# Fixed row regions per expert, and routing by groups of 512 tokens, in a chain of six token blocks on one core

**Profiler page.** The page is one execution under the profiler, slowest core; times in us unless marked ns, Lnnn a source line. Parts: engine busy times, 40 slices in busy tenths (PEclk is TensorE's granted clock), DMA queues, the critical chain, the costliest instruction groups (busy, mean ns, idle before and its releaser), DMA issues.

```text
span 1089.1 us, 13666 instructions
## 1 busy us (share of the span) xinstructions
PE 817.3 (75%) x3674; PEld 548.9 (50%) x3675; DVE 468.4 (43%) x1388; ACT 370.8 (34%) x1012; POOL 360.9 (33%) x378
## 2 busy tenths in 40 slices
PE   5966999918988948999637459962699968349990
PEld 2333777703553426777413238851477743228870
DVE  4712222347565603222276522227566664622224
ACT  3200133335534100333242015534365533005552
POOL 0371133350000660233341735545000000754555
PEclk9987999967998979999859669995799989759995
DMA  8931133150000121332290234424000000234438
GB/s 292 313 143 63 44 107 107 64 174 1 1 0 1 65 90 39 92 107 92 89 346 15 92 121 155 151 94 136 1 1 1 1 0 1 79 124 142 148 109 241
DMA packets 79775, 104.54 MB, mean 96 GB/s; under 512 B 10422, under 2 KB 68150, under 8 KB 79158
## 3 DMA queue, kind: packets, MB, share of 16 engines
q1 hardware_dynamic: 65318, 64.51, 19.2%
q0 software_dynamic: 14400, 39.34, 10.2%
HBM read 56.23 MB, written 47.58 MB: 95 GB/s over the span
## 4 chain that ended last, share of the span: by engine, by line
PE 67%; DVE 10%; issue 9%; ACT 5%; DMA 4%; SPq 3%; another core or an unknown queue 1%; POOL 1%; DVEq 0%; ACTq 0%
PE bank L804 16%; PE bank L823 10%; PE bank L717 8%; PE bank L728 6%; PE bank L860 4%; PE bank L779 3%; PE bank L704 3%; PE bank L911 3%; PE bank L813 2%; DMA XT<-f_result_rows 2%; PE bank L685 2%; SPq L393 2%; ACT XT L472 2%; PE bank L945 2%; PE bank L972 2%
## 5 line engine op out<-in xcount | busy, mean ns | idle before, releaser
L413 POOL DMA_INDIRECT f_result_rows<-arena x172 | 165.4, 962 | 289.2 <-ACT arena L524 266.3
L413 POOL DMA_INDIRECT slot_rows<-XN,slots x128 | 139.2, 1088 | 314.4 <-DVE slots L1146 276.6
L804 PE MATMUL bank<-w,arena 128*128 x688 | 203.3, 417 | 6.6 <-issue 4.7
L1243 DVE COPY arena<-bank 88x128 f32<-88x128 f32 (+1 forms) x250 | 65.2, 285 | 242.8 <-PE bank L813 221.5
L804 PEld LDWEIGHTS bank<-w,arena 128*128 128x128 f32 x688 | 129.0, 190 | 40.7 <-issue 11.3
L823 PE MATMUL bank<-w,arena 88*128 (+1 forms) x500 | 136.5, 381 | 0.0
L728 PE MATMUL bank<-f_s,arena 128*128 128x256 f32 (+1 forms) x256 | 76.8, 455 | 70.7 <-DVE X L1201 45.2
L685 PE MATMUL bank<-ident,XN 128*128 128x128 f32 x192 | 41.1, 331 | 111.8 <-DVE XN L1064 96.6
L717 PE MATMUL bank<-XT,f_s 128*128 128x512 f32 (+1 forms) x256 | 119.0, 621 | 7.0 <-issue 4.5
L728 PEld LDWEIGHTS bank<-f_s,arena 128*128 128x128 f32 (+1 forms) x256 | 55.1, 225 | 93.3 <-DVE X L1201 50.4
L511 ACT ACTIVATE arena<-bank 128x256 f32<-128x256 f32 x172 | 65.7, 384 | 102.8 <-PE bank L779 102.6
(11 more groups left out here) (133 smaller groups left out, 1048.3 us busy)
## 6 DMA issues: line engine op xcount, KB each, us to landing
arena<-slot_rows SPq DMA_DIRECT2D x172, 128.0 KB
XN<-f_result_rows SPq DMA_DIRECT2D x16, 512.0 KB, 5.9
XT<-f_result_rows SPq DMA_DIRECT2D x32, 256.0 KB, 6.3
slot_rows<-zeros SPq DMA_DIRECT2D x1, 6016.0 KB, 20.3
w<-in_f_w SPq DMA_DIRECT2D x1, 4096.0 KB, 14.7
w<-in_f_w SPq DMA_DIRECT2D x1, 2816.0 KB
f_result_rows<-arena POOLq DMA_INDIRECT x172
X<-in_x SPq DMA_DIRECT2D x4, 512.0 KB, 4.7
```

Source lines behind the costliest of these rows:

```text
L413: pool.indirect_dma_start(out=dst, out_offset=bass.IndirectOffsetOnAxis(ap=idx, axis=0), in_=src, in_offset=None).then_inc(done.sem, 16)
L804: last = pe.matmul(bank[2 + q % 2][:, 0:2 * m.H], xsT[q % 2][:, k, :], L["w13"][:, k, bass.ds(e, 1), :], start=(k == 0), stop=(k == KD - 1))
L1243: last = dve.tensor_copy(hT[q % 2][0:kp, k, :], bank[4 + q % 2][0:kp, k * P:(k + 1) * P])
```

**Timings so far.**

| | us |
|---|---|
| time, median of 3 runs | 1089.42 (1088.62 to 1091.84) |
| the profiled execution: its own time | 1090.9 |
| its span in the trace | 1089.1 |
| TensorE matmuls busy | 817.3 (75%) |
| VectorE busy | 468.4 (43%) |
| ScalarE busy | 370.8 (34%) |
| GpSimd busy | 360.9 (33%) |

**Task.**

```python
def moe(x):                       # x is layernormed, (T, 256)
    scores = sigmoid(x @ gate_w)
    _, idx = top_k(scores + bias, 2)
    w = take(scores, idx); w = w / sum(w)
    y = sum over the two chosen e of w_e * (silu(x @ W1[e]) * (x @ W3[e])) @ W2[e]
    return y + (silu(x @ s1) * (x @ s3)) @ s2

x = x + 0.5 * moe_f0(layernorm(x))
x = x + hgrn(layernorm(x))        # gated linear recurrence over 256 steps
x = x + 0.5 * moe_f0(layernorm(x))
x = x + 0.5 * moe_f1(layernorm(x))
x = x + attention(layernorm(x))   # 8 sequences of 256, 4 heads
x = x + 0.5 * moe_f1(layernorm(x))
```

**Patch.**

- Each expert has a fixed region of 2176 slot rows in DRAM (16 regions). A group's tokens have their places as soon as that group and those ahead of it are counted, by a count carried from group to group; a second set of packed slots is worked out later for the map of the result rows. The 6 MB of zeros written to the slot rows at the start go away; instead each mixture writes 128 rows of zeros behind each expert's last row. The first row of every tile is read from a register.
- Routing goes by groups of 512 tokens: choice, positions and 8 scatters a group, between which the shared products of f0 are interleaved; the tiles begin only after all shared products and the map of slots, as before.
- Transposes go in pairs to one PSUM bank with one copy by ScalarE; the normalisation moves to ScalarE (all tiles in f1 and attention, two of four in f0); the roots of the layernorm are taken a group at a time, between the copies. The logits are four products of 128 columns side by side in the array's columns.
- A token's second results go to a buffer of their own (Y2) in one DMA a group instead of two to XT, and both weighted adds are on VectorE, a group at a time; the weights are worked out behind the tiles.
- The attention's loop over pairs of sequences is unrolled, its copy of XT by GpSimd is dropped, and the output bias is added on GpSimd. The recurrence transposes groups 1 to 3 among its projections.

The core of the diff:

```diff
...
+SPACE = 2048 + P
...
-        x_rows = nc.dram_tensor("slot_rows", (MOE1.TILES * P, D), F32, kind="Internal").ap()
+        x_rows = nc.dram_tensor("slot_rows", (MAXE * SPACE, D), F32, kind="Internal").ap()
...
-            sp.wait_ge(zeros_set, 1)
-            sp.dma_start(x_rows.rearrange("(n p) d -> p n d", p=P),
-                         zeros[:, :].unsqueeze(1).broadcast_to((P, MOE1.TILES, D))).then_inc(rows_set, 16)
...
+                sp.wait_ge(*s["ends"](1))
+                _, ends = nc.values_load_multi_w_load_instructions(
+                    f_end[0:1, 0:E], engines=(mybir.EngineType.SP,), min_val=0, max_val=E * SPACE - P,
+                    skip_runtime_bounds_check_because="an expert has at most as many rows as there are tokens")
+                for e in range(E):
+                    sp.dma_start(x_rows[bass.ds(ends[e], P), :], zeros[:, :]).then_inc(s["filled"].sem, 16)
...
-                    sp.dma_start(xs[q], x_rows[bass.ds(j * P, P), :]).then_inc(s["row_in"][q].sem, 16)
...
+                    sp.dma_start(xs[q], x_rows[bass.ds(row, P), :]).then_inc(s["row_in"][q].sem, 16)
...
-                    for k in range(KD):
-                        sp.dma_start(XT[:, k, g * GW:(g + 1) * GW].rearrange("p (t d) -> p t d", t=GT),
-                                     second[g][:, :, k * P:(k + 1) * P]).then_inc(s["y_in"][g].sem, 16)
+                    sp.dma_start(Y2[:, g * GT:(g + 1) * GT, :], second[g]).then_inc(s["y_in"][g].sem, 16)
...
-                pool.wait_ge(*s["slotted"](1))
-                for i in range(NTT):
-                    for k in range(2):
-                        scatter(x_rows, slots[:, k, i:i + 1], XN[:, i, :], s["rows_out"])
+                for g in range(NG):
+                    pool.wait_ge(*s["slotted"](g + 1))
+                    for i in range(GT * g, GT * (g + 1)):
+                        for k in range(2):
+                            scatter(x_rows, slots[:, k, i:i + 1], XN[:, i, :], s["rows_out"])
...
-                    pool.wait_ge(*s["weighted1"](i + 1))
-                    pool.tensor_tensor(X[:, i, :], XN[:, i, :], X[:, i, :], ALU.add).then_inc(s["combined1"].sem, 1)
...
+                follows = stages[n + 1] if n + 1 < len(stages) else None
+                if follows and follows["kind"] == "a":
+                    pool.wait_ge(*follows["xn_act"](NTT))
+                    for g in range(NG):
+                        span = slice(GT * g, GT * (g + 1))
+                        pool.tensor_tensor(X[:, span, :], X[:, span, :], abo[:, :].unsqueeze(1).broadcast_to((P, GT, D)),
+                                           ALU.add).then_inc(follows["bo"].sem, 1)
...
+            def normalise(s, g):
+                act.wait_ge(*s["shift"](g + 1))
+                for i in range(GT * g + s["nd"], GT * (g + 1)):
+                    act.activation(XN[:, i, :], X[:, i, :], ACT.Identity, scale=rs[:, i:i + 1],
+                                   bias=shift[:, i:i + 1]).then_inc(s["xn_act"].sem, 1)
+
+            def copy_pairs(s, g, banks):
+
+                for h in range(2):
+                    act.wait_ge(*s["xT_psum"](2 * g + h + 1))
+                    at = (GT * g + 2 * h) * P
+                    act.activation(XT[:, :, at:at + 2 * P], bank[banks[h]][:, :].rearrange("p (k n) -> p k n", k=KD),
+                                   ACT.Copy).then_inc(s["xT"].sem, 1)
...
+            def transpose_pairs(s, g, banks):
+
+                for h in range(2):
+                    if g:
+                        pe.wait_ge(*s["xT"](2 * (g - 1) + h + 1))
+                    for t in (2 * h, 2 * h + 1):
+                        normalised(pe, s, g, t)
+                        for k in range(KD):
+                            at = k * 2 * P + t % 2 * P
+                            last = pe.transpose(bank[banks[h]][:, at:at + P], XN[:, GT * g + t, k * P:(k + 1) * P], ident[:, :])
+                    last.then_inc(s["xT_psum"].sem, 1)
...
+                    if g:
+                        pe.wait_ge(*s["slotted"](g))
+                        pe.wait_ge(*s["carried"](g))
+                    pe.transpose(bank[7][:, 0:P], lgT, ident[:, :]).then_inc(s["lg_psum"].sem, 1)
...
+                        for t in range(GT):
+                            last = pe.matmul(bank[6][t * Q:(t + 1) * Q, 0:P], L["router"][:, k, :],
+                                             XT[:, k, (GT * g + t) * P:(GT * g + t + 1) * P],
+                                             start=(k == 0), stop=(k == KD - 1))
...
-                loaded(pe, s["kind"] + "_router")
                 for g in range(NG):
-                    for t in range(GT):
-                        transpose_x(s, g, t)
-                    if g:
-                        logits_back(g - 1)
+                    transpose_pairs(s, g, (0, 1))
+                    if g and nk > 1:
+                        shared_up(2 * g - 1)
+                        positions(g - 1)
+                    if g == 0:
+                        loaded(pe, s["kind"] + "_router")
                     logits(g)
-                logits_back(NG - 1)
-                loaded(pe, s["kind"] + "_shared")
-                shared_up(0, 2)
-                positions()
-                shared_up(2, 3 * nk)
-                pe.wait_ge(*s["scored"](1))
-                shared_down(0)
+                    if g == 0:
+                        loaded(pe, s["kind"] + "_shared")
+                        if s["prev"] is not None and s["prev"]["mixes"]:
+                            pe.wait_ge(*s["prev"]["shared_added"](NTT))
+                    if nk > 1:
+                        shared_up(2 * g)
+                    logits_back(g)
+                    if nk == 1:
+                        positions(g)
+                if nk > 1:
+                    shared_up(2 * NG - 1)
+                    positions(NG - 1)
+                    shared_up(2 * NG)
+                    pe.wait_ge(*s["slotted"](NG))
+                    pe.wait_ge(*s["carried"](NG))
+                    shared_down(0)
+                    shared_up(2 * NG + 1)
+                    shared_up(2 * NG + 2)
+                    shared_down(1)
+                    shared_up(2 * NG + 3)
+                    shared_down(2)
+                    shared_down(3)
+                else:
+                    for n in range(NG):
+                        shared_up(n)
+                    pe.wait_ge(*s["slotted"](NG))
+                    pe.wait_ge(*s["carried"](NG))
+                    for g in range(NG):
+                        shared_down(g)
                 slot_tokens()
...
             def combine(s, g):
 
-                dve.wait_ge(*s["y_in"][g](16 * (1 + KD)))
+                dve.wait_ge(*s["shared_added"](GT * (g + 1)))
+                dve.wait_ge(*s["y_in"][g](32))
+                for i in range(GT * g, GT * (g + 1)):
+                    dve.scalar_tensor_tensor(X[:, i, :], XN[:, i, :], wts[:, 0, i:i + 1], X[:, i, :],
+                                             ALU.mult, ALU.add).then_inc(s["combined1"].sem, 1)
                 for i in range(GT * g, GT * (g + 1)):
                     dve.wait_ge(*s["combined1"](i + 1))
-                    x = X[:, i, :].rearrange("p (k d) -> p k d", k=KD)
-                    dve.scalar_tensor_tensor(x, XT[:, :, i * P:(i + 1) * P], wts[:, 1, i:i + 1], x,
+                    dve.scalar_tensor_tensor(X[:, i, :], Y2[:, i, :], wts[:, 1, i:i + 1], X[:, i, :],
                                              ALU.mult, ALU.add).then_inc(s["x_new"].sem, 1)
...
+                def place(g):
+
+                    span = slice(GT * g, GT * (g + 1))
+                    dve.wait_ge(*s["pos_psum"](g + 1))
+                    ranks = bank[7][:, P:P + GT * E].rearrange("p (t e) -> p t e", e=E)
+                    chain(dve.tensor_tensor(pos, ranks, carry(g).unsqueeze(1).broadcast_to((P, GT, E)), ALU.add))
+                    for k in range(2):
+                        chain(dve.tensor_tensor(tmp, by_expert(f_oh[k], g), pos, ALU.mult))
+                        chain(dve.tensor_reduce(f_slotf[:, k, span], tmp, AX.X, ALU.add))
+                    dve.tensor_copy(slots[:, :, span], f_slotf[:, :, span]).then_inc(s["slotted"].sem, 1)
+                    dve.tensor_tensor(f_carry[(g + 1) % 2][:, 0:E], carry(g), bank[7][:, P + GT * E:P + (GT + 1) * E],
+                                      ALU.add).then_inc(s["carried"].sem, 1)
+                    dve.wait_ge(*s["carried"](g + 1))
...
+                def close_slots():
+
+                    flat = "p a b -> p (a b)"
+                    tiles_f, cum, base = f_tilf[:, 0:E], f_cum[:, 0:E], f_base[:, 0:E]
+                    si = closed_slots[:, :, :].rearrange(flat)
                     chain(dve.tensor_tensor(base, cum, tiles_f, ALU.subtract))
-                    chain(dve.tensor_scalar(base, base, float(P), None, ALU.mult))
-                    chain(dve.tensor_tensor(pos, p0, base.unsqueeze(1).broadcast_to((P, NTT, E)), ALU.add))
```

(164 more changed lines are left out.)

492 lines of the change are left out of this document (260 added, 232 removed).

**Outcome.** New time over old: 0.9472, so faster.

| | us |
|---|---|
| time before, median of 8 runs | 1088.9 (1084.1 to 1091.8) |
| time after, median of 8 runs | 1029.87 (1028.9 to 1035.9) |
| ratio after / before | 0.9472, 95% interval 0.9450 to 0.9494 |
| span in the trace, before and after | 1089.1 and 1026.4 |

The kernel became 5.3% faster, some 58 us, where 105 us were forecast. 1029.9 lies above the range of 955 to 1015.

The account below looks back on a forecast made before the run. Bound taken: in f1 a serial path of counting all tokens, then 32 scatters; in f0 TensorE's busy time. Gains 52 + 35 + 28 = 115 us, less 10 us of costs: 1089.4 - 105 = 984 us, range 955 to 1015.

Parts of the forecast that it names:

- the joins: Three places where results come back: weighting by groups cuts about 14 us before TensorE's first transpose to 7, 7 us less each.
- the end: End of the kernel, where the last results come back: 7 us less, counted within the 28 us for returning results.
- the f0 parts: Ahead of f0's tiles: TensorE's 89.5 busy us remain, idle time falls 20 us in the second mixture, 15 in the first: 35.
- the f1 parts: Ahead of f1's tiles: scatters start after one group, so each part takes 62 instead of 88.4 us; 26 less, twice: 52.
- the forecast's 115 us: Whole kernel: summed gain of 52 us in f1, 35 in f0 and 28 where results come back, before costs.
- 15 + 42 + 5: Each f1 part: first scatter at 15 us, 32 scatters in 42, 5 to land and load, giving 62 us.
- 10 us set off for the whole kernel: Cost against the gain: zero rows, 8 to 16 DMAs a mixture, second computation of slots, TensorE waiting for each group's places.
- The rival: Whole kernel: queue sharing stalls engines, turns of waits eat 115 us, tiles 10% slower (about 37 us): 1115 us; slower 0.03.

**Why the forecast had the direction right and the size wrong.**

**What the change moved.** The kernel became 58 us faster (1088.9 to 1029.9). Cut at the same events, the span's 62.7 us come from: the first f0 part 19.2 (123.3 to 104.1 us), the second 15.5 (109.6 to 94.1), the joins where results come back 24.4 and the end 2.5, and the two f1 parts 0.6 and 0.3. Those are 62.5 us. The tiles themselves stayed at 97.1 us in f0. Two further changes nearly cancel: the recurrence became 3.5 us longer (84.1 to 87.6) and the attention 4.0 shorter (142.2 to 138.2).

**Right in number, by luck: the f0 parts.** The forecast took 20 us from the second mixture and 15 from the first, all out of TensorE's idle time, and said that TensorE's 89.5 busy us remain. The trace shows 15.5 and 19.2, together 34.7, but only 16.5 of them are idle time; 18.1 are busy time. The logits' products alone, four side by side instead of one wide, went from 9.2 to 3.0 and from 8.8 to 3.0 us, which the sum did not have. The largest change in idle time is that the map's marks, whose products had 14.0 and 12.5 us of gaps beside the scatters, now come after the scatters have ended; a wait of 10.7 and 9.2 us behind a late ScalarE copy took most of that back. The rest is many small waits. With all scatters held back until the last group had its places the copy's wait went and the marks' gaps returned (13.4 and 13.2 us), and the f0 parts were only 1.5 and 0.1 us longer. What the interleaving of the shared products is worth by itself was not tried.

**Right: the joins; less at the end.** Forecast 28 us, measured 26.9: 7.4, 9.0 and 8.0 at the three joins against 7 each, and 2.5 at the end against 7. Both weighted adds go by groups on VectorE, and TensorE's first transpose comes 6.4 instead of 13.9 us after the first weighting.

**Wrong: the f1 parts, forecast at 26 us less each, measured at 0.6 and 0.3.** This term is the miss: 52 of the forecast's 115 us, and 105 less 52 is 53, near the measured 58. The forecast took as the bound of the kernel before that no token has its place until all are counted, and that 32 scatters then follow one after another (first at 32.5 us after TensorE's first transpose, last ended at 76.6 of 84.9). That is near the truth: what stood directly ahead of the tiles were TensorE's shared products, whose hand-overs had gaps of up to 6.7 us beside those scatters. The forecast then started the scatters at 15 us and ended the sum when they end: 62 us. The scatters did start early (at 11.5 us) and did end 22 us ahead of the first expert product. But the step "15 + 42 + 5", 15 us to the first scatter, 42 for all of them and 5 to land and load, held only if nothing else took longer than 62 us. TensorE and VectorE's own path did, and took 84.3 and 84.1. It has three pieces; of them the sum had only TensorE's waiting for each group's places, as a part of 10 us set off for the whole kernel:

- *A turn is a chain.* The next group is normalised only after VectorE has chosen for the group before, and each turn goes from ScalarE's normalisation over TensorE's transposes, ScalarE's copies, the logits, a table load and a sigmoid to VectorE's choice and places. It takes 10.3 us, four of them 41; the kernel before had its first scatter after 32.5 us, all groups routed. In the kernel with all scatters held, where the f1 part is this routing and then all the scatters, it takes 93 us, against 85 before, and its last place comes 9.3 us later than before. So the fixed regions buy 9 us net by early scatters, and the turns cost about as much.
- *A stall of 10 us, made by the early scatters themselves.* While the first two groups' 16 scatters ran, one copy by ScalarE, with ScalarE idle for 10.7 to 14.1 us ahead of it, held up TensorE by 9.2 to 10.7 us, once in each mixture. With the second group's scatters held until the third group's places, 8.3 and 8.5 us came off the f1 parts and 11.3 off the f0 parts together, and the kernel took 1004.7 us (ratio to before 0.9245 against 0.9472). This is the largest single cost that the forecast lacked, 25 us by the medians and 28 between the two traces; without it the kernel came inside the forecast's range. The forecast had stalls of TensorE and VectorE only in its rival; the 10 us that it set off were for zero rows, the second computation of slots and TensorE waiting for places. The Trainium skill, SBUF — State Buffer, section Who interferes with whom, says that PE and ACT never wait on anyone, which speaks of SBUF ports; the trace shows a ScalarE that starts some 10 us late beside scatters, so if the page holds the path is not an SBUF port; no run here shows which it is.
- *The shared products and the marks now stand behind the routing.* In f1 nothing of them is put into the turns, so from the last place to the first expert product pass 32.6 us, in which VectorE is busy for 26.6 and TensorE for 25.7. Moving two of TensorE's four products (7.4 us) into the turns gained nothing, and moving VectorE's multiplies forward as well shortened this stretch by only 0.3 and 0.4 us, since the waits went on to the next hand-over. Thinning VectorE's adds, 4.4 and 4.2 us of its work, shortened it by 3.0 and 2.9 us. So here it is largely VectorE's stream that holds TensorE: tile lists, slots, marks with a comparison of 2.29 us each, and adds, in a fixed order. How far the stretch would shrink with all of the marks taken out was not tried.

**The rival.** The rival was that scatters, fills and loads share the queues with instruction fetch, that TensorE and VectorE stall, that each group's chain becomes a turn of waits which eats the whole gain, and that the tiles run 10% slower. The stall beside scatters and the turn of waits came true, at about half of the gain. The tiles did not slow down (97.1 us in f0 before and after; 81.2 and 81.6 in the first f1). Its 1115 us was also not the sum of its terms: with the gain gone and 37 us added to 1089.4 it would be 1126.

The main cause of the measured 58 us is thus the f0 parts, 34.7 us, about half of it idle time and half work that TensorE no longer does or does faster, and the joins and the end, 26.9 us of TensorE's idle time. The main cause of the missing 47 is that f1's parts stayed at 84 us, with a 41 us chain of turns, a 10 us stall beside the scatters, and 33 us of work serial behind them.

**What to carry to other kernels.**

When the wait that ends last is taken away, sum up every other chain to the same event, not the removed one alone: here the scatters' chain fell to 63 us and the part stayed at 84. A stage cut in groups pays a full round of hand-overs for each group, unless other work fills the waits: in f0's second turn, with shared products in it, TensorE waits 0.4 us, in f1's 4.6 at one place. A term that comes out right may do so for another reason: compare busy and idle time apart, as with f0's 35 us. And look at what runs beside newly overlapped scatters: an engine that doesn't touch them may start late, and holding back 8 of them a mixture was worth 2.4% here.

**What was not expected of the hardware.**

- ScalarE idled for 10.7 to 14.1 us ahead of one copy in each mixture while scatters by indirect DMA ran back to back, and went on within 3 us of the end of the 16th. With all scatters held back until the last places, the longest TensorE wait behind any of these copies was 0.5 us.
- In f0, 32 small TensorE products beside scatters came with gaps of 0.5 to 3.3 us, 14.0 and 12.5 us in all; with the scatters over they took 1.0 us together. In f1 such products ran beside scatters without gaps, 32 in 1.5 us, so running scatters alone are not the whole condition.
- A scatter's issue of 0.96 us became 3.0 us beside VectorE's 2.29 us comparison, in GpSimd's and VectorE's timelines of the kernel with all scatters held:

```profile
575.50 3.01 POOL L460 DMA_INDIRECT slot_rows<-XN,slots  x1 [0.30 <-issue]
```

```profile
575.38 2.29 DVE L1307 TENSOR_TENSOR Y<-iota,arena 128x2048 f16<-128x2048 f32 x1
```

- A change of ScalarE's function cost 1.28 us each time. The Trainium skill, ScalarE: Activation LUTs, section What ACT_TABLE_LOAD costs, gives 1283 ns for the load and adds a drain of 1380 ns; the trace agrees with the load and shows no drain: the load at 517.54 ends at 518.82, and the sigmoid starts at 518.84; the instruction ahead of the load ended at 517.53.
